# Layer 0's update made token by token in two 512-column products from tile 7 on, and turned on its way through DRAM and VectorE; tile 1's experts ahead of the x transposes

## The chip, the core and the metric

The kernel runs on one core of a Trainium2 chip. A core has five engines that run their own instruction streams and meet at semaphores: TensorE (PE, with its weight loads shown as PEld), VectorE (DVE), ScalarE (ACT), GpSimd (POOL) and SyncE (SP), and 16 DMA engines that the streams' queues feed. The metric is the device time of one execution in microseconds (us). Before the change it is 536.01 us, the median of 3 runs (535.65 to 536.07).

## The reference

Two adapter layers on x of shape (64, 64, 1024) in float32, each added to its input:

```
x = x + Bx @ A[adapter].T        with Bx = x @ B[adapter].T      (rank 16, one adapter of 64 for each sequence)
x = x + x @ W.T + 2 * lora(x)                                     (W: 1024 x 1024)
  logits = x @ Wr.T + 5 * onehot(language)                        (8 experts)
  gates  = softmax of the two highest logits, 0 for the others
  h      = x @ A1[e].T   for all 8 experts, rank 16 each
  lora   = sum over e of gates[e] * h[e] @ B1[e].T
```

## The kernel before, in words

The 64 sequences of 64 tokens are 4096 rows, worked in T = 32 tiles of P = 128 tokens (two sequences, so two adapters, in a tile). The layer-1 weights stay in SBUF, transposed, with the experts' A and the router beside them: 128 + 8 + 1024 = 1160 columns, in three parts of 512, 324 and 324 columns. Each product of float32 numbers is made of three products of rounded halves (hi by hi, lo by hi, hi by lo), so a part takes 24 matmuls for the 8 chunks of 128 inputs (L466).

Tile n on PE, in the order written in the loop over n: in an even n the B products of tiles n+1 and n+2 (`make_bx`, L367); part 0 (24 matmuls of 512 columns: experts' h, logits, first outputs); the layer-0 update of tile n+1 (`add_l0`, L385: eight products of 128 columns, added in PSUM to the transposed x that lies there already); 18 matmuls of part 1; the turn of the gated h (`turn_gated`, L355); 6 more; 12 of part 2; the lora products of parts 0 and 1 (L479); 12 of part 2; its lora product. All engines' orders are written out by hand; there is no scheduler.

The others, in tile n. DVE: after the B products (in an even n) it folds them into bx_t for two tiles (`bx_half_part`, `bx_rest`, L763 to L778), alternating with ACT's copies (L607, L614); then, when part 0 is there, it chooses the two experts and weighs h (L796 to L823); takes the low half of the next tile's x (x_lo); copies the turned gated values (L829); transposes x of tile n+3 from SBUF into PSUM in 32 x 32 blocks (L725), its b (L736) and the a of tile n+2 (L743). ACT: exp for the weights (L629), the high half of the next x (L621), the copy of x of tile n+3 from PSUM for its B products (L596), three copies of the outputs (L638), and the high half of a (L587). POOL subtracts the low half of a (L296) and gathers the adapters' rows of a and b by indirect DMA (L271, L277). SP loads x (four DMAs of 128 KB a tile, L229, in an order that lets 32 x 32 blocks finish the transpose) and stores the outputs (L257).

A wait of an engine stands before the instruction that needs it, and everything behind it on that engine waits too. For example `turn_gated` waits for gate_step, the last of DVE's expert instructions, and `bx_rest` for ACT's pair_ready.

The functions that the diff touches, with the profile's line numbers:

## Time and profile before

| | |
|---|---|
| median of 3 runs | 536.01 us (535.65 to 536.07) |
| the profiled execution | 535.63 us, of which the span from first to last instruction is 533.8 |
| granted TensorE clock | 0.997 of full speed |
| busy: PE, DVE, ACT, POOL | 98%, 61%, 39%, 32% of the span |
| DMA | 60.42 MB, 113 GB/s on average; the SP queue's packets take 24.1% of the 16 engines' span, POOL's 13.8% |

A row of the timeline gives start, duration, engine, line, operation, out<-in by tile names, shape and count; in brackets how long the engine was idle before it and who ended that. Matmuls overlap, so PE's cost is the distance between starts, not the duration. Names of buffers are shown without their number.

### The profile page before, as it was taken

The numbers are of one execution on the slowest core, as the hardware profiler recorded it, in microseconds if no ns is written. First come the engines' busy times: TensorE is split into PE (matmuls) and PEld (weight loads), VectorE is DVE, ScalarE is ACT, GpSimd is POOL, SyncE is SP. The second block draws the span as 40 slices with busy tenths as digits, with TensorE's granted clock in tenths as the row PEclk, the third lists the DMA queues.
The fourth block names the chain that finished last, engine by engine and source line by source line (L and its number), as shares of the span: only waits on it lengthen the run. The fifth ranks groups of instructions, "written<-read, shape, count | busy, mean of one in ns | idle before, by whom it ended". The sixth has DMA issues, their size and how long they took to land.

```text
span 533.8 us, 9378 instructions
## 1 busy us (share of the span) xinstructions
PE 522.1 (98%) x3500; PEld 477.6 (89%) x3500; DVE 325.5 (61%) x829; ACT 210.7 (39%) x493; POOL 173.5 (32%) x162
## 2 busy tenths in 40 slices
PE   6899999999999999999999999999999999999997
PEld 5788899998999999899999989999898999989897
DVE  4888676755567665556765555686555668555321
ACT  4646433425344242524424353442435344343311
POOL 6462322334322343432134342323433222341100
PEclk9999999999999999999999999999999999999999
DMA  8933523444332344333244433324443333421101
GB/s 333 319 100 107 147 89 90 124 129 129 92 117 85 95 128 129 125 94 110 69 120 128 129 112 96 101 79 129 128 126 107 96 100 89 129 88 41 41 40 41
DMA packets 30865, 60.42 MB, mean 113 GB/s; under 512 B 4316, under 2 KB 20060, under 8 KB 30820
## 3 DMA queue, kind: packets, MB, share of 16 engines
q1 hardware_dynamic: 24144, 38.81, 24.1%
q0 software_dynamic: 6656, 20.98, 13.8%
q8 instruction: 28, 0.46, 0.4%
q14 instruction: 17, 0.14, 0.1%
q10 hardware_dynamic: 20, 0.03, 0.0%
HBM read 43.02 MB, written 16.78 MB: 112 GB/s over the span
## 4 chain that ended last, share of the span: by engine, by line
PE 87%; DVE 8%; DMA 2%; ACT 2%; issue 1%; ACTq 0%; DVEq 0%
PE o_bank L466 71%; PE o_bank L479 8%; PE x_bank L385 4%; PE b_bank L367 3%; DVE a_raw L743 1%; DMA b_in<-in_L_cond_B_dram,b_run 1%; DVE x_bank L725 1%; DVE w_lo L700 1%; DVE x_lo L700 1%; PE b_bank L355 1%; ACT bx_pair L614 1%; DMA ids<-in_itok_B_dram 0%; DVE b_raw L736 0%; PE o_bank L455 0%; DVE top_no L803 0%
## 5 line engine op out<-in xcount | busy, mean ns | idle before, releaser
L466 PE MATMUL o_bank<-w_hi,x_hi 128*128 128x512 f32 (+1 forms) x744 | 258.0, 347 | 0.0
L466 PE MATMUL o_bank<-w_hi,x_lo 128*128 128x512 f32 (+1 forms) x744 | 252.5, 339 | 0.0
L466 PE MATMUL o_bank<-w_lo,x_hi 128*128 128x512 f32 (+1 forms) x744 | 251.8, 338 | 0.0
L296 POOL TENSOR_TENSOR a_t<-a_raw,a_t 64x1024 fp32r<-64x1024 f32 x30 | 72.0, 2399 | 283.8 <-ACT a_t L587 283.8
L466 PEld LDWEIGHTS o_bank<-w_hi,x_hi 128*128 128x128 f32 x744 | 140.2, 188 | 12.7 <-issue 3.0
L466 PEld LDWEIGHTS o_bank<-w_hi,x_lo 128*128 128x128 f32 x744 | 139.9, 188 | 10.9
L466 PEld LDWEIGHTS o_bank<-w_lo,x_hi 128*128 128x128 f32 x744 | 140.2, 188 | 10.0
L596 ACT COPY xt<-x_bank 128x512 f32<-128x512 f32 x64 | 37.6, 588 | 122.0 <-DVE x_bank L725 118.9
L725 DVE STREAM_TRANSPOSE x_bank<-x_in 128x512 f32<-128x512 f32 x60 | 67.4, 1168 | 0.0
L271 POOL DMA_INDIRECT a_in<-in_L_cond_A_dram,a_run x64 | 60.9, 951 | 19.2 <-issue 19.2
L743 DVE STREAM_TRANSPOSE a_raw<-a_in 128x1024 f32<-128x1024 f32 x32 | 64.1, 2002 | 0.0
L638 ACT COPY out_sb<-o_bank 128x324 f32<-128x324 f32 (+1 forms) x96 | 39.7, 452 | 59.1 <-PE o_bank L479 59.1
L796 DVE SCALAR_TENSOR_TENSOR logit<-is_lang,o_bank 128x8 f32<-128x8 f32 x32 | 5.1, 160 | 89.5 <-PE o_bank L466 89.5
L629 ACT ACTIVATE expd<-top 128x1 f32<-128x1 f32 x32 | 9.4, 295 | 96.7 <-DVE top L799 96.7
L614 ACT COPY bx_pair<-bx_half 32x128 f32<-32x128 f32 x120 | 35.6, 297 | 23.7 <-DVE bx_half L763 21.5
L700 DVE TENSOR_TENSOR x_lo<-x_bank,x_hi 128x512 fp32r<-128x512 f32 x64 | 40.9, 680 | 0.7 <-ACT x_hi L621 0.7
L277 POOL DMA_INDIRECT b_in<-in_L_cond_B_dram,b_run x32 | 31.9, 997 | 22.6 <-DVE a_t L700 11.8
L385 PEld LDWEIGHTS x_bank<-bx_t,a_t 128*128 128x128 f32 x256 | 33.4, 191 | 2.9 <-issue 0.4
L621 ACT CAST x_hi<-x_bank 128x512 fp32r<-128x512 f32 x64 | 33.8, 579 | 4.2 <-PE x_bank L385 4.2
L771 DVE TENSOR_TENSOR bx_all<-bx_half,bx_pair 128x128 f32<-128x128 f32 x30 | 9.5, 318 | 41.9 <-ACT bx_pair L614 41.9
L587 ACT CAST a_t<-a_raw 128x1024 fp32r<-128x1024 f32 x32 | 33.6, 1048 | 3.0 <-DVE a_raw L743 3.0
L763 DVE TENSOR_TENSOR bx_half<-b_bank,bx_swap 128x128 f32<-128x128 f32 x30 | 8.6, 286 | 40.6 <-ACT bx_swap L607 40.6
(102 smaller groups left out, 483.4 us busy)
## 6 DMA issues: line engine op xcount, KB each, us to landing
out_dram<-out_sb SPq DMA_DIRECT2D x31, 512.0 KB, 2.9
x_in<-in_x_dram SPq DMA_DIRECT2D x120, 128.0 KB, 3.7
w_in<-in_L_cond_W_dram SPq DMA_DIRECT2D x6, 512.0 KB, 8.5
x_in<-in_x_dram SPq DMA_DIRECT2D x2, 512.0 KB, 3.2
out_sb<-in_L_cond_W_dram SPq DMA_DIRECT2D x2, 512.0 KB, 14.6
a_in<-in_L_cond_A_dram,a_run POOLq DMA_INDIRECT x64, 3.5
w_in<-in_L_cond_A_dram SPq DMA_DIRECT2D x1, 512.0 KB, 4.6
b_in<-in_L_cond_B_dram,b_run POOLq DMA_INDIRECT x32, 2.9
```

The costliest lines, as they stand in the source:

```text
L271: pool.indirect_dma_start(a_in[:, m % 2, b, :], None, l0_A_runs, bass.IndirectOffsetOnAxis(ap=a_run[:, m * BPT + b:m * BPT + b + 1], axis= ...
L296: nc.gpsimd.tensor_tensor(lower, a_raw[Q:P, :], lower.bitcast(F32), ALU.subtract).then_inc(a_lo_ready, 1)
L385: mm = pe.matmul(X[m % 2][h][:, c * P:(c + 1) * P], a_t[:, d:d + P], bx_t[:, m % 2, :], start=False, stop=True, skip_group_check=True)
L466: mm = pe.matmul(O[part][:, 0:hi - lo], xs[:, n % 2, c, :], w[:, c, lo:hi], start=(k == 0), stop=(k == K3 - 1), skip_group_check=True)
L479: mm = pe.matmul(O[part][:, skip:hi - lo], gt[:, :], lb[:, lo + skip - NH:hi - NH], start=False, stop=(k == 2), skip_group_check=True)
L596: nc.scalar.copy(xt[:, m % 2, chunks(h), :], bank_chunks(X[m % 2][h])).then_inc(xt_ready, 1)
L614: nc.scalar.copy(bx_pair[q * SQ:(q + 1) * SQ, :], bx_half[o * SQ:(o + 1) * SQ, :]).then_inc(pair_ready, 1)
L621: nc.scalar.copy(x1_hi[:, m % 2, chunks(h), :], bank_chunks(X[m % 2][h])).then_inc(x1_hi_ready, 1)
L638: nc.scalar.copy(out_sb[:, n % 2, lo + skip - NH:hi - NH], O[part][:, skip:hi - lo]).then_inc(out_ready[part], 1)
L700: return nc.vector.tensor_tensor(dst, raw, hi.bitcast(F32), ALU.subtract)
L725: nc.vector.transpose(X[m % 2][h][:, :].rearrange("p (k g i) -> p k g i", k=CB, i=SQ), src[:, chunks(h), :, :]).then_inc(xT_ready, 1)
L743: nc.vector.transpose(a_raw[:, :].rearrange("p (k i f) -> p f k i", k=C, i=SQ), a_in[:, m % 2, :, :].rearrange("p b (f r) -> p f b r", r=R ...
```

## The change

From tile K = 7 on, the update of layer 0 is made the other way round: bx_t is the stationary operand and a the moving one (`make_delta`), so that it comes out as 128 tokens by 1024 columns in two products of 512. It is made two tiles ahead (in tile n for n+2) into the PSUM banks DB, which no x uses any more. It then has to be turned and added to x: ACT copies it to SBUF (`d_copy_part`), SP stores it to a DRAM buffer, waits, and loads it back in the block order of x (`turn_delta`); POOL adds x (`add_delta`), DVE transposes the sum in 32 x 32 blocks within SBUF (`turn_x1_half`), and ACT and DVE take high and low halves from there instead of from PSUM. d_sb, dq and x1_t lie in slots of w_in that are free after the start.

For the B products DVE transposes x straight from SBUF to SBUF (`turn_x_half`, L725 and L596 before), so ACT's copy of x is gone for these tiles. The B products move from even to odd tiles, for n+2 and n+3, from tile 5 on; x_in has four slots, a_raw and a_t two. The turn of the gated values comes after all 24 matmuls of part 1, in every tile. In tile 1 the x transposes of tile 3 go behind the choice of experts. Up to tile 6 the update is as before.

```diff
+    XS = 4
+    K = 7
...
+    d_rows = nc.dram_tensor("d_rows", [2, P, D], F32, kind="Internal").ap()
...
-        x_in = sb("x_in", [P, 2, G, F])
+        x_in = sb("x_in", [P, XS, G, F])
...
-        a_raw = sb("a_raw", [P, D])
+        a_raw = sb("a_raw", [P, 2, D])
         b_raw = sb("b_raw", [P, 2, C, SQ])
-        a_t = sb("a_t", [P, D], F32R)
+        a_t = sb("a_t", [P, 2, D], F32R)
...
+        d_sb = w_in[:, 0, :]
+        dq = w_in[:, 1, :].rearrange("p (g f) -> p g f", g=G)
+        x1_t = w_in[:, 2, :].rearrange("p (k m) -> p k m", k=C)
...
+        DB = X[1]
...
-            return tuple(m for m in (n + 1, n + 2) if n % 2 == 0 and m < T)
+            if n < K - 2:
+                return (n + 1, n + 2) if n % 2 == 0 else ()
+            return tuple(m for m in (n + 2, n + 3) if n % 2 == 1 and m < T)
+
+        def a_tiles(n):
+
+            if n < K - 4:
+                return (n + 2,)
+            if n == K - 4:
+                return (n + 2, n + 3)
+            return tuple(m for m in (n + 3,) if m < T)
...
+        def b_tiles(n):
+
+            if n == 1:
+                return (3, 4)
+            if n < K - 3:
+                return (n + 3,)
+            if n == K - 3:
+                return (n + 3, n + 4)
+            return tuple(m for m in (n + 4,) if m < T)
...
+        def turned(n):
+
+            if n % 2 == 1 or n < K - 3:
+                return ()
+            return tuple(m for m in (n + 3, n + 4) if m < T)
+
+        def old_turned(n):
+
+            return (3, 4) if n == 1 else (n + 3,) if n + 3 < K else ()
+
+        def x_tiles(n):
+
+            if n == K - 5:
+                return (n + 4, n + 5)
+            return tuple(m for m in (n + (4 if n < K - 5 else 5),) if m < T)
 
         def bx_made(n):
 
             return 2 + sum(len(bx_tiles(k)) for k in range(1, n + 1))
...
+        def wait_used(eng, m):
+
+            if m < K:
+                eng.wait_ge(l0_psum, HB * (m + 1))
+            else:
+                eng.wait_ge(d_psum, HB * (m - K + 1))
...
+            def reload_x(m):
+                if m < XS + 2:
+                    sp.wait_ge(x_psum, HB * (m - XS + 1))
+                elif m - XS < K:
+                    sp.wait_ge(xT_ready, HB * (m - XS - 1))
+                else:
+                    sp.wait_ge(x1q_ready, m - XS - K + 1)
+                load_x(sp, m)
+
+            def turn_delta(m):
+                j = m - K
+                sp.wait_ge(d_copied, HB * (j + 1))
+                sp.dma_start(d_rows[j % 2], d_sb).then_inc(d_stored, 16)
+                sp.wait_ge(d_stored, 16 * (j + 1))
+                if j > 0:
+                    sp.wait_ge(x1t_ready, HB * j)
+                rows = d_rows[j % 2].rearrange("(g i) d -> i g d", i=SQ)
+                for c in range(NQ):
+                    sp.dma_start(dq[c * SQ:(c + 1) * SQ, :, :],
+                                 rows[:, :, c * F:(c + 1) * F]).then_inc(dq_loaded, 16)
...
+            for n in range(T):
+                for m in x_tiles(n):
+                    reload_x(m)
+                if K <= n + 2 < T:
+                    turn_delta(n + 2)
+                if n < T - 1:
...
+            def add_delta(m):
+                j = m - K
+                pool.wait_ge(dq_loaded, 16 * NQ * (j + 1))
+                pool.wait_ge(x_loaded[m % XS], x_count(m))
+                nc.gpsimd.tensor_tensor(dq[:, :, :], dq[:, :, :], x_in[:, m % XS, :, :], ALU.add).then_inc(x1q_ready, 1)
...
+            pool.wait_ge(a_lo_ready, 2)
+            reload_b(3)
+            reload_a(3)
+            pool.wait_ge(a_lo_ready, 3)
+            reload_b(4)
+            reload_a(4)
+
+            for m in range(3, T):
+                a_lo_part(m, min(m + (1 if m <= K else 2), T - 1), min(m + 1, T - 1))
+                pool.wait_ge(a_lo_ready, m + 1)
+                if m - 1 >= K:
+                    add_delta(m - 1)
+                    pool.wait_ge(x1q_ready, m - K)
+                if m == K:
+                    reload_b(m + 2)
+                if (m + 2 if m < K else m + 3) < T:
+                    reload_b(m + 2 if m < K else m + 3)
+                if m + 2 < T:
+                    reload_a(m + 2)
+            add_delta(T - 1)
...
-                pe.wait_ge(xt_ready, HB * (m + 1))
+                if m < K:
+                    pe.wait_ge(xt_ready, HB * (m + 1))
+                else:
+                    pe.wait_ge(t1_ready, HB * (m - K + 1))
...
+            def make_delta(m):
+                j = m - K
+                pe.wait_ge(bx_step, bx_count(m + 1))
+                pe.wait_ge(a_lo_ready, m + 1)
+                for h in range(HB):
+                    if j > 0:
+                        pe.wait_ge(d_copied, HB * (j - 1) + h + 1)
+                    pe.matmul(DB[h][:, :], bx_t[:, m % 2, :], a_t[:, m % 2, h * BANK:(h + 1) * BANK],
+                              start=True, stop=True).then_inc(d_psum, 1)
...
-                if n + 1 < T:
+                if n + 1 < K:
                     add_l0(n + 1)
-                make_part(n, 1, 0, 18)
+                if K <= n + 2 < T:
+                    make_delta(n + 2)
+                make_part(n, 1, 0, K3)
                 turn_gated(n)
-                make_part(n, 1, 18, K3)
...
-                if m > 0:
-                    act.wait_ge(l0_psum, HB * m)
-                nc.scalar.copy(a_t[:, :], a_raw[:, :]).then_inc(a_hi_ready, 1)
+                if m > 1:
+                    wait_used(act, m - 2)
+                nc.scalar.copy(a_t[:, m % 2, :], a_raw[:, m % 2, :]).then_inc(a_hi_ready, 1)
...
+                if m < K:
+                    act.wait_ge(l0_psum, HB * m + h + 1)
+                    src = bank_chunks(X[m % 2][h])
+                else:
+                    act.wait_ge(x1t_ready, HB * (m - K) + h + 1)
+                    src = x1_t[:, chunks(h), :]
+                nc.scalar.copy(x1_hi[:, m % 2, chunks(h), :], src).then_inc(x1_hi_ready, 1)
...
+            def d_copy_part(m):
+                j = m - K
+                if j > 0:
+                    act.wait_ge(d_stored, 16 * j)
+                for h in range(HB):
+                    act.wait_ge(d_psum, HB * j + h + 1)
+                    nc.scalar.copy(d_sb[:, h * BANK:(h + 1) * BANK], DB[h][:, :]).then_inc(d_copied, 1)
...
-                    xt_part(3)
+                if n % 2 == 0 and n >= K - 1:
+                    for m in a_tiles(n):
+                        a_hi_part(m)
+                if K <= n + 1 < T:
+                    x1_hi_part(n + 1)
                 exp_part(n)
-                if n + 1 < T:
+                if n + 1 < K:
                     x1_hi_part(n + 1)
-                if n + 3 < T:
-                    xt_part(n + 3)
-                for part in range(NP):
-                    out_part(n, part)
-                if n + 2 < T:
-                    a_hi_part(n + 2)
+                for m in old_turned(n):
+                    xt_part(m)
+                if K <= n + 2 < T:
+                    d_copy_part(n + 2)
+                out_part(n, 0)
+                out_part(n, 1)
+                if n < K - 1 or n % 2 == 1:
+                    for m in a_tiles(n):
+                        a_hi_part(m)
+                out_part(n, 2)
...
+            def turn_x_half(m, h):
+                dve.wait_ge(x_loaded[m % XS], x_count(m))
+                dve.wait_ge(bx_psum, m - 1)
+                src = x_in[:, m % XS, :, :].rearrange("p g (j k) -> p k g j", k=C)
+                nc.vector.transpose(xt[:, m % 2, chunks(h), :].rearrange("p k (g i) -> p k g i", i=SQ),
+                                    src[:, chunks(h), :, :]).then_inc(t1_ready, 1)
+
+            def turn_x1_half(m, h):
+                dve.wait_ge(x1q_ready, m - K + 1)
+                dve.wait_ge(x1_lo_ready, HB * m)
+                src = dq[:, :, :].rearrange("p g (j k) -> p k g j", k=C)
+                nc.vector.transpose(x1_t[:, chunks(h), :].rearrange("p k (g i) -> p k g i", i=SQ),
+                                    src[:, chunks(h), :, :]).then_inc(x1t_ready, 1)
...
-                if m > 0:
-                    dve.wait_ge(a_lo_ready, m)
-                nc.vector.transpose(a_raw[:, :].rearrange("p (k i f) -> p f k i", k=C, i=SQ),
+                if m > 1:
+                    dve.wait_ge(a_lo_ready, m - 1)
+                raw = a_raw[:, m % 2, :]
+                cols = raw.rearrange("p (k i f) -> p f k i", k=C, i=SQ) if m < K else \
+                    raw.rearrange("p (i f) -> p f i", i=SQ)
+                nc.vector.transpose(cols,
                                     a_in[:, m % 2, :, :].rearrange("p b (f r) -> p f b r", r=R)).then_inc(aT_ready, 1)
...
+                turn_again = K <= n + 1 < T
+                if n >= K - 1 and n % 2 == 0:
+                    for m in turned(n)[0:1]:
+                        for h in range(HB):
+                            turn_x_half(m, h)
+                    for m in a_tiles(n):
+                        aT_part(m)
+                tiles = bx_tiles(n)
+                for k, m in enumerate(tiles):
                     bx_half_part(m)
+                    if turn_again:
+                        turn_x1_half(n + 1, k)
                     bx_rest(m)
                 if n == 1:
                     a_lo_part(2)
-                    xT_part(3)
+                if turn_again:
+                    for h in range(len(tiles), HB):
+                        turn_x1_half(n + 1, h)
                 choose_experts(n)
                 weigh_experts(n)
+                for m in old_turned(n)[0:1] if n == 1 else ():
+                    xT_part(m)
                 if n + 1 < T:
                     x1_lo_part(n + 1)
                 gated_t_part(n)
-                if n + 3 < T:
-                    xT_part(n + 3)
-                if n == 1:
-                    bT_part(3)
-                if n + 3 < T:
-                    bT_part(n + 3)
-                if n + 2 < T:
-                    aT_part(n + 2)
+                for m in old_turned(n)[1:] if n == 1 else old_turned(n):
+                    xT_part(m)
+                for m in turned(n)[1:] if n >= K - 1 else turned(n):
+                    for h in range(HB):
+                        turn_x_half(m, h)
+                for m in b_tiles(n):
+                    bT_part(m)
+                if n < K - 1 or n % 2 == 1:
+                    for m in a_tiles(n):
+                        aT_part(m)
```

VectorE in a tile with B products, before (an even tile; bx_half and bx_all make up bx_t for a tile, logit begins the choice of experts):

```order
L763 TENSOR_TENSOR bx_half<-b_bank,bx_swap 128x128 [waits swap_ready]
L771 TENSOR_TENSOR bx_all<-bx_half,bx_pair 128x128 [waits pair_ready,bx_step]
L773 TENSOR_TENSOR bx_own<-bx_all,own 128x128 [waits bx_step]
L775 CAST bx_hi<-bx_own 128x128 [waits bx_step]
L778 SCALAR_TENSOR_TENSOR bx_t<-bx_hi,minus_odd,bx_own 128x128 [waits l0_psum,bx_step]
L763 TENSOR_TENSOR bx_half<-b_bank,bx_swap 128x128 [waits swap_ready]
L771 TENSOR_TENSOR bx_all<-bx_half,bx_pair 128x128 [waits pair_ready,bx_step]
L773 TENSOR_TENSOR bx_own<-bx_all,own 128x128 [waits bx_step]
L775 CAST bx_hi<-bx_own 128x128 [waits bx_step]
L778 SCALAR_TENSOR_TENSOR bx_t<-bx_hi,minus_odd,bx_own 128x128 [waits l0_psum,bx_step]
L796 SCALAR_TENSOR_TENSOR logit<-is_lang,o_bank 128x8 [waits lid_ready,h_psum]
```

The same place after (tile 7, one of the odd tiles; the lines are those of the changed kernel, and w_in<-w_in is a half of the sum turned by `turn_x1_half`):

```order
L915 TENSOR_TENSOR bx_half<-b_bank,bx_swap 128x128 [waits swap_ready]
L874 STREAM_TRANSPOSE w_in<-w_in 128x512 [waits x1_lo_ready,x1q_ready]
L923 TENSOR_TENSOR bx_all<-bx_half,bx_pair 128x128 [waits pair_ready,bx_step]
L925 TENSOR_TENSOR bx_own<-bx_all,own 128x128 [waits bx_step]
L927 CAST bx_hi<-bx_own 128x128 [waits bx_step]
L930 SCALAR_TENSOR_TENSOR bx_t<-bx_hi,minus_odd,bx_own 128x128 [waits d_psum,bx_step]
L915 TENSOR_TENSOR bx_half<-b_bank,bx_swap 128x128 [waits swap_ready]
L874 STREAM_TRANSPOSE w_in<-w_in 128x512 [waits x1_lo_ready,x1q_ready]
L923 TENSOR_TENSOR bx_all<-bx_half,bx_pair 128x128 [waits pair_ready,bx_step]
L925 TENSOR_TENSOR bx_own<-bx_all,own 128x128 [waits bx_step]
L927 CAST bx_hi<-bx_own 128x128 [waits bx_step]
L930 SCALAR_TENSOR_TENSOR bx_t<-bx_hi,minus_odd,bx_own 128x128 [waits d_psum,bx_step]
```

Two half transposes that wait for POOL's sum have come between the steps of bx_t; the logit instruction follows as before.

POOL in two tiles of the middle, before (a_t is the low half of a, the DMAs are the gathers):

```order
L296 TENSOR_TENSOR a_t<-a_raw,a_t 64x1024 [waits b_loaded1,a_lo_ready,a_loaded1,diag_ready,a_hi_ready]
L277 DMA b_in<-in_L_cond_B_dram,b_run 128x256 [waits bT_ready,a_lo_ready]
L271 DMA a_in<-in_L_cond_A_dram,a_run 128x512 [waits aT_ready]
L271 DMA a_in<-in_L_cond_A_dram,a_run 128x512
L296 TENSOR_TENSOR a_t<-a_raw,a_t 64x1024 [waits b_loaded0,a_lo_ready,a_loaded0,diag_ready,a_hi_ready]
```

And after (w_in<-w_in,x_in is the sum of `add_delta`):

```order
L382 TENSOR_TENSOR a_t<-a_raw,a_t 64x1024 [waits b_loaded0,a_lo_ready,a_loaded1,diag_ready,a_hi_ready]
L374 TENSOR_TENSOR w_in<-w_in,x_in 128x1024 [waits x_loaded1,dq_loaded,a_lo_ready]
L353 DMA b_in<-in_L_cond_B_dram,b_run 128x256 [waits bT_ready,x1q_ready]
L347 DMA a_in<-in_L_cond_A_dram,a_run 128x512 [waits aT_ready]
L347 DMA a_in<-in_L_cond_A_dram,a_run 128x512
L382 TENSOR_TENSOR a_t<-a_raw,a_t 64x1024 [waits b_loaded1,a_lo_ready,a_loaded0,diag_ready,a_hi_ready]
```

The sum stands behind the low half of a and ahead of the gathers.

ACT in a tile without B products, before (exp, the high half of x, the copy of x, the outputs, the high half of a):

```order
L629 ACTIVATE expd<-top 128x1 [waits gate_step]
L621 CAST x_hi<-x_bank 128x512 [waits l0_psum,o_psum] x2
L596 COPY xt<-x_bank 128x512 [waits xT_ready,bx_psum] x2
L638 COPY out_sb<-o_bank 128x376 [waits o_psum,out_stored1]
L638 COPY out_sb<-o_bank 128x324 [waits o_psum] x2
L587 CAST a_t<-a_raw 128x1024 [waits l0_psum,aT_ready]
```

And after (an even tile; w_in<-x_bank is the copy of the product):

```order
L701 CAST a_t<-a_raw 128x1024 [waits d_psum,aT_ready]
L740 CAST x_hi<-w_in 128x512 [waits x1t_ready,o_psum] x2
L756 ACTIVATE expd<-top 128x1 [waits gate_step]
L748 COPY w_in<-x_bank 128x512 [waits d_psum,d_stored]
L748 COPY w_in<-x_bank 128x512 [waits d_psum]
L765 COPY out_sb<-o_bank 128x376 [waits o_psum,out_stored0]
L765 COPY out_sb<-o_bank 128x324 [waits o_psum] x2
```

The high half of x has moved ahead of exp, the product's copy stands behind it in place of the copy of x, and a's high half has gone to the front.

## Rows read from the trace of the kernel before

**Rows 1.** The page's busy time of PE: us, share of the span, instructions.
```profile
PE 522.1 (98%) x3500; PEld 477.6 (89%) x3500; DVE 325.5 (61%) x829; ACT 210.7 (39%) x493; POOL 173.5 (32%) x162
```
**Rows 2.** The page's chain that ended last, by engine.
```profile
PE 87%; DVE 8%; DMA 2%; ACT 2%; issue 1%; ACTq 0%; DVEq 0%
```
**Rows 3.** Timeline of PE, tiles 17 to 19 (start us, duration, engine, line, operation).
```profile
296.49 0.40 PE L466 MATMUL o_bank<-w_hi,x_hi 128*128 128x512 f32 x1
...
302.06 1.00 PE L385 MATMUL x_bank<-bx_t,a_t 128*128 128x128 f32 x8
...
302.90 0.36 PE L466 MATMUL o_bank<-w_hi,x_hi 128*128 128x324 f32 x1
...
305.63 0.27 PE L355 MATMUL b_bank<-ident,gated 128*128 128x128 f32 x1
...
312.68 0.50 PE L466 MATMUL o_bank<-w_hi,x_hi 128*128 128x512 f32 x1
...
327.89 0.40 PE L466 MATMUL o_bank<-w_hi,x_hi 128*128 128x512 f32 x1
```
**Rows 4.** Timeline of DVE and ACT in tile 17, same columns.
```profile
302.26 0.16 DVE L796 SCALAR_TENSOR_TENSOR logit<-is_lang,o_bank 128x8 f32<-128x8 f32 x1 [5.53 <-PE o_bank L466]
...
302.67 0.29 ACT L629 ACTIVATE expd<-top 128x1 f32<-128x1 f32 x1 [4.61 <-DVE top L799]
...
302.87 1.05 ACT L621 CAST x_hi<-x_bank 128x512 fp32r<-128x512 f32 x2
...
304.19 0.29 DVE L823 TENSOR_TENSOR gated<-o_bank,gate 128x128 f32<-128x128 f32 x1
...
305.93 0.29 DVE L829 CAST gt_hi<-b_bank 128x128 fp32r<-128x128 f32 x1 [0.26 <-PE b_bank L355]
...
306.47 2.23 DVE L725 STREAM_TRANSPOSE x_bank<-x_in 128x512 f32<-128x512 f32 x2
...
309.18 2.00 DVE L743 STREAM_TRANSPOSE a_raw<-a_in 128x1024 f32<-128x1024 f32 x1
```
**Rows 5.** Timeline of PE in tile 1, around the turn.
```profile
52.84 0.30 PE L466 MATMUL o_bank<-w_hi,x_lo 128*128 128x324 f32 x1
53.94 0.33 PE L355 MATMUL b_bank<-ident,gated 128*128 128x128 f32 x1 [0.80 <-DVE gated L823]
```
**Rows 6.** Timeline of tile 4, with B products: PE's first matmul, then DVE.
```profile
92.79 0.50 PE L466 MATMUL o_bank<-w_hi,x_hi 128*128 128x512 f32 x1
...
93.86 0.29 DVE L763 TENSOR_TENSOR bx_half<-b_bank,bx_swap 128x128 f32<-128x128 f32 x1 [2.57 <-ACT bx_swap L607]
...
96.79 0.28 DVE L763 TENSOR_TENSOR bx_half<-b_bank,bx_swap 128x128 f32<-128x128 f32 x1
98.47 0.29 DVE L771 TENSOR_TENSOR bx_all<-bx_half,bx_pair 128x128 f32<-128x128 f32 x1 [1.40 <-ACT bx_pair L614]
...
99.38 0.35 DVE L778 SCALAR_TENSOR_TENSOR bx_t<-bx_hi,minus_odd,bx_own 128x128 fp32r<-128x128 f32 x1
99.69 0.16 DVE L796 SCALAR_TENSOR_TENSOR logit<-is_lang,o_bank 128x8 f32<-128x8 f32 x1
```
**Rows 7.** SP: four x loads issued alone, landings; stores; four loads behind a store.
```profile
42.16 1.74 SPq L229 DMA_DIRECT2D x_in<-in_x_dram  x4
...
DMA to landing us min/median/max: 2.7/3.1/3.1
...
DMA to landing us min/median/max: 2.6/2.9/4.6
...
DMA to landing us min/median/max: 3.5/3.7/3.8
```
**Rows 8.** Groups by line and the page: POOL's and ACT's operations on 1024 columns.
```profile
L300 POOL TENSOR_TENSOR lb_lo<-lb_t,lb_hi 128x1024 fp32r<-128x1024 f32 x1 | 2.4, 2402 | 0.2 <-ACT lb_hi L581 0.2
L296 POOL TENSOR_TENSOR a_t<-a_raw,a_t 64x1024 fp32r<-64x1024 f32 x30 | 72.0, 2399 | 283.8 <-ACT a_t L587 283.8
L587 ACT CAST a_t<-a_raw 128x1024 fp32r<-128x1024 f32 x32 | 33.6, 1048 | 3.0 <-DVE a_raw L743 3.0
```

57 lines of the change are left out of this document (24 added, 33 removed).

## The prediction

> **What bounds the kernel now.** I read the busy shares first, then the chain of waits, then the timeline tile by tile. TensorE (PE) is busy 98% of the span [rows 1] and holds 87% of the chain that ended last [rows 2]. So the time is a sum of matmul pitches, and nothing on another engine matters until PE waits for it. Tiles come in pairs: from the first matmul of tile 17 to that of tile 18 is 16.19 us, with the B products of two tiles at its end, and from there to tile 18 is 15.21 [rows 3]. All clocks below start at a tile's first 512-column matmul. Part 0 lasts 302.06 - 296.49 = 5.57, the layer-0 update 302.90 - 302.06 = 0.84, and the 18 matmuls of part 1 before the turn of the gated values 2.73, 0.152 each [rows 3]. The granted clock is 0.997 of full on average, so all is priced at full clock.
>
> **What it takes from PE.** Eight 128-column products (0.84) become two of 512. A 512-column product goes every 5.57 / 24 = 0.232 [rows 3], so two are 0.46 and each update gives 0.38 of its 0.84. There are 25 such tiles (7 to 31): 9.5 us. Bounds: 0.38 is the most; if one weight load shows beside each product, as the eight short ones suggest (0.105 each), the gain is 0.2 a tile, 5 us.
>
> The turn moves from after 18 to after 24 matmuls of part 1. It is then due at 5.57 + 0.46 + 24 x 0.152 = 9.66 in a tile with the new product. The experts need 2.22 from the first logit instruction (302.26) to the end of the gated product (304.48) [rows 4], so the logit may start as late as 7.4 without a wait.
>
> Tile 1: its turn starts at 53.94, where the last matmul started at 52.84; with a pitch of 0.15 it loses 0.9 [rows 5]. The pair of x transposes (2.2) that stood ahead of the experts goes behind, and the turn is 0.9 later too: the whole 0.9 goes. Against it, in tile 4 VectorE (DVE) now turns x for tiles 7 and 8 (four half transposes, 4.3) and then both b (1.25) before the B products at 15.2. Its logit is at 6.9 [rows 6]; from logit to the start of the x transposes is 306.47 - 302.26 - 0.26 = 3.95 [rows 4]; end 16.4. By then the first b is there earlier: about 0.8 of waiting, once. These two cancel.
>
> **What it adds off PE: the round trip.** The product of tile m is made in tile m-2 and must be back, turned, in tile m-1. Its steps, counted from the logit start c of tile m-2, since the copy stands behind exp on ScalarE (ACT): exp at +0.41, the next ACT instruction 0.20 later, two copies as long as the two casts, 1.05: +1.66 [rows 4]. SyncE (SP) issues the store: 512 KB land in 2.9 [rows 7]. Four loads of 128 KB: alone on the queue they are issued in 1.74, so the last starts 1.31 after the first, and land 3.1 after issue [rows 7]: 4.4. GpSimd (POOL) adds x over 128 x 1024: 2.40, as for the same shape in L300 [rows 8]. With 0.3 for four hand-overs (0.03 from the turn to the cast in [rows 4]; I take 0.08) that is 1.66 + 2.9 + 4.4 + 2.4 + 0.3 = 11.7.
>
> On the two legs in memory the Trainium skill ("DMA: Bandwidth & Descriptors", Anatomy of one DMA, for GpSimd's path) has about 2.0 us plus bytes over 436 GB/s. That would be 3.2 for the store and 1.31 + 2.3 for the loads, an estimate from that page, 0.5 less in sum than the rows; the stall below would be 0.6 a pair instead of 1.1. The rows decide.
>
> **Where it is awaited.** In an odd tile the turn of x1 sits on DVE between bx_half and bx_all, for both tiles of the pair, and the whole of bx_t, logit and gate stands behind it. Let x be the time in the odd tile at which POOL's sum is there. A half transpose is 1.1 (2.23 for two [rows 4]). Then bx_all to the end of bx_t is 1.30, the next bx_half starts 0.08 before that, bx_all follows 1.68 later (the second half transpose, 0.29 + 1.1, fits beside the pair copies), and the logit 1.22 after [rows 6]. So c = x + 0.1 + 1.1 + 1.30 - 0.08 + 1.68 + 1.22 = x + 5.3, gated = x + 7.6, and PE waits x + 7.6 - 9.66 = x - 2.05. (bx_t for the product itself is ready at x + 2.5, due at 5.57: no wait until x = 3.1.) Without any lateness bx_half is at 1.07, and c at 6.9, as in [rows 6].
>
> In an even tile DVE first turns x and a, then both x1 halves, then the logit: c = x' + 2.15, at least 5.77.
>
> The even tile's x'. By the round trip: odd c + 11.7 - (15.21 - 0.38 + wait) = x + 5.3 + 11.7 - 14.83 - x + 2.05 = 4.2. But POOL runs the low half of a for the next tile ahead of the sum, and that comes late: from the logit to the end of a's transpose is 311.18 - 302.26 = 8.92, less the x transposes that have moved away (2.13) and less 0.26 of waiting: 6.5 [rows 4]; ACT's cast 1.05, POOL's subtraction 2.40, the sum 2.40 [rows 8], hand-overs 0.15: 12.5, so x' = 5.0. That decides. c = 7.15; exp waits some 0.15 for the x1 casts now ahead of it; gated at 9.5, just in time (0.1 lost at most).
>
> Then x = 7.15 + 0.15 + 11.7 - (16.19 - 0.38) = 3.15, and the odd tile waits 3.15 - 2.05 = 1.1. The wait is put into the round trip's own clock, so it neither grows nor heals: 1.2 a pair with the even tile's 0.1, in some 11.5 pairs (tiles 8 to 30): 13.8 us. Everything else fits: bx's x transposes for tile n+4 end at about 14.2 in an even tile, due at 14.8; ACT loses the xt copies and gains the product's; the x loads on SP wait for the same sum, at 5.0, and are issued before the store at 9.
>
> **Sum**, against the profiled execution (535.63, span 533.8 and 1.8 around it; median of the runs 0.4 more): 535.6 - 9.5 - 0.9 + 0.8 + 13.8 + 0.4 = 540.2; I say 540.5. The wait moves one for one with the round trip and with POOL's path, so 0.1 us on them is 1.2 us on the result. A measurement of this kernel tells 0.2%, 1.1 us, from no change.
>
> **Rivals.**
> A, the forecast: the round trip is about 1 us too long for the odd tile. 536 to 547. For it: every term is a row. Against: two of them hang on 0.1 us.
> B, it fits, and the kernel is faster. Mechanism: the loads find an idle queue and land at the low rows, 2.6 for the store and 1.31 + 2.7 for the loads [rows 7], 0.7 less, and DVE's SBUF transposes (1.0 for 512 columns at the rate of a's 2.00 [rows 4]) bring POOL's subtraction forward a little. The wait falls to 0.4 a pair: 535.6 - 9.6 + 4.6 + 0.4 = 531. It decides from x below 2.8 (a wait of 0.8 a pair is break-even). The page's rule above points this way.
> C, contention. In the even tile POOL issues the gathers of a and b right after its sum, from 5.3 to 9, SP the x loads from 5, and the store at 9 runs into them. If the loads take 3.7, as behind a store, and the store 3.4, between its median and 4.6 [rows 7], the trip is 1.1 longer, x = 4.25, bx_t is late too, and the wait is 2.3 a pair: 535.6 - 9.6 + 26.5 + 0.4 = 553. Against it: 2.9 is the stores' median.
>
> **Chances.** A 0.55, B 0.28, C 0.17. Faster by over 0.2%: B less its upper edge and A's lowest, 0.28. Within: 0.08. Slower: 0.64. The range reaches over B and nearly to C: 529 to 554; A's own is 536 to 547.
>
> **What would show it.** PE's list of waits: the turn (b_bank from gated) some 11 times in odd tiles, 1 us each, by A; hardly at all by B; with the 512-column product waiting for bx_t by C. DVE's first half transpose of w_in in an odd tile starts near 3.2 (A), under 2.6 (B), over 4 (C); in an even tile near 5.0, released by POOL. POOL's sum in an even tile starts as its own subtraction ends (A) or as the loads land. The two products start 0.23 apart and part 1 0.46 after part 0; 0.6 or more would break the first term. A pair of tiles is 31.40 - 0.76 + 1.2 = 31.8 long. I am wrong if the sum is awaited by loads in both tiles, or if PE waits somewhere that I priced at nothing: the B products for the x transposes, or part 0 for x_lo.

## The result, and the profile after

The changed kernel takes 559.45 us (557.22 to 560.41), the kernel before 536.04 on the same chip: a ratio of 1.0428, 95% interval 1.0413 to 1.0444. It is slower, as forecast, but by 23.4 us instead of 4.5, and outside the range of 529 to 554. The profiled execution took 559.42, its span is 557.6.

Busy time (us, share of the span, instructions) of the kernel after, beside [rows 1]:
```profile
PE 521.3 (93%) x3350; PEld 463.0 (83%) x3350; DVE 381.9 (68%) x879; ACT 215.2 (39%) x493; POOL 233.4 (42%) x187
```
PE fell from 98% to 93%: it now waits. Its list of waits (us in total, times, longest) says for whom:
```profile
PE x_bank L499 <- DVE bx_t L930: 12.4, 13, 1.6
PE b_bank L455 <- DVE gated L975: 11.3, 25, 0.7
...
PE b_bank L470 <- DVE b_raw L885: 1.2, 1, 1.2
```
Both of the first two stand behind the turn of x1: once at the new product, once at the turn of the gated values. The timeline of PE, tiles 16 to 18, answers to [rows 3]:
```profile
295.52 0.40 PE L579 MATMUL o_bank<-w_hi,x_hi 128*128 128x512 f32 x1
...
301.09 0.63 PE L499 MATMUL x_bank<-a_t,bx_t 128*128 128x512 f32 x2
...
305.50 0.33 PE L455 MATMUL b_bank<-ident,gated 128*128 128x128 f32 x1 [0.21 <-DVE gated L975]
...
310.74 1.08 PE L470 MATMUL b_bank<-xt,b_raw 128*32 128x128 f32 x32
311.75 0.50 PE L579 MATMUL o_bank<-w_hi,x_hi 128*128 128x512 f32 x1
...
317.78 0.73 PE L499 MATMUL x_bank<-a_t,bx_t 128*128 128x512 f32 x2 [0.18 <-DVE bx_t L930]
...
322.77 0.33 PE L455 MATMUL b_bank<-ident,gated 128*128 128x128 f32 x1 [0.69 <-DVE gated L975]
...
327.90 0.40 PE L579 MATMUL o_bank<-w_hi,x_hi 128*128 128x512 f32 x1
```
The even tile 16 lasts 16.23, the odd tile 17 16.15; over tiles 8 to 27 an even one has 16.2 on average and an odd one 16.9. Without a wait they would last 15.8 and 14.8 (the pair of before, 31.4, less twice 0.38 and with the B products in the even tile). The products themselves are as forecast: part 0 ends at 301.09, and part 1 starts 0.46 later. What is late stands on VectorE, GpSimd and SyncE. First DVE in tiles 16 and 17, answering to [rows 4, 6]:
```profile
300.74 2.29 DVE L874 STREAM_TRANSPOSE w_in<-w_in 128x512 f32<-128x512 f32 x2 [2.05 <-POOL w_in L374]
302.94 0.13 DVE L948 SCALAR_TENSOR_TENSOR logit<-is_lang,o_bank 128x8 f32<-128x8 f32 x1
...
312.46 0.29 DVE L915 TENSOR_TENSOR bx_half<-b_bank,bx_swap 128x128 f32<-128x128 f32 x1 [2.52 <-ACT bx_swap L721]
315.39 1.19 DVE L874 STREAM_TRANSPOSE w_in<-w_in 128x512 f32<-128x512 f32 x1 [2.63 <-POOL w_in L374]
316.50 0.25 DVE L923 TENSOR_TENSOR bx_all<-bx_half,bx_pair 128x128 f32<-128x128 f32 x1
...
320.50 0.16 DVE L948 SCALAR_TENSOR_TENSOR logit<-is_lang,o_bank 128x8 f32<-128x8 f32 x1
```
Times within a tile are counted from its first matmul. In the odd tile 17 DVE has bx_half at 0.7 and then stands for 2.63 us, until 3.64, for POOL's sum. The prediction's x, the time at which this sum is there in an odd tile, is 4.35 on average over tiles 9 to 27 (the logit at 9.5), where 3.15 was forecast. In the even tile the sum is there at 5.2 (forecast 5.0), and the logit at 7.42 (7.15). So the one that is late is the trip that starts in an even tile. POOL and SP in the same tiles, beside [rows 7, 8]:
```profile
295.80 2.42 POOL L382 TENSOR_TENSOR a_t<-a_raw,a_t 64x1024 fp32r<-64x1024 f32 x1 [9.04 <-DMA w_in<-d_rows]
298.30 2.41 POOL L374 TENSOR_TENSOR w_in<-w_in,x_in 128x1024 f32<-128x1024 f32 x1
300.98 0.96 POOL L353 DMA_INDIRECT b_in<-in_L_cond_B_dram,b_run  x1 [0.27 <-POOL w_in L374]
302.24 0.94 POOL L347 DMA_INDIRECT a_in<-in_L_cond_A_dram,a_run  x1 [0.30 <-issue]
303.49 0.95 POOL L347 DMA_INDIRECT a_in<-in_L_cond_A_dram,a_run  x1 [0.31 <-issue]
...
312.95 2.40 POOL L374 TENSOR_TENSOR w_in<-w_in,x_in 128x1024 f32<-128x1024 f32 x1 [3.16 <-issue]
```
```profile
304.92 0.34 SPq L312 DMA_DIRECT2D d_rows<-w_in  x1
308.43 1.73 SPq L318 DMA_DIRECT2D w_in<-d_rows  x4
...
322.18 0.34 SPq L312 DMA_DIRECT2D d_rows<-w_in  x1
325.29 1.73 SPq L318 DMA_DIRECT2D w_in<-d_rows  x4
```
From the store's issue to the first load, which waits for its landing, are 3.51 us in tile 16 and 3.11 in tile 17; over tiles 8 to 28 it is 3.98 on average in the even tiles (3.0 to 4.84) and 2.79 in the odd. What differs is the traffic beside it. Per stretch of these two stores (length; busy time of PE, PEld, DVE, ACT, POOL; clock; DMA share; GB/s):
```profile
304.90:308.40 3.50, 3.29 (x22) 3.03 (x21) 3.40 (x9) 0.16 (x1) 1.02 (x1) 1.00 0.78 287
322.20:325.30 3.10, 2.53 (x17) 2.53 (x18) 3.01 (x8) 0.00 (x0) 0.00 (x0) 1.00 0.42 169
```
In the even tile the gathers of a and b that POOL issued from 300.98 on are still moving: 0.48 MB of their packets start within the store of tile 16, none within that of tile 17.

### The profile page after: what moved, and what is told of

Read it like the earlier page. It is cut to its first block and busy times, and to the rows that moved or that the text cites. A ratio compares the mean times of both kernels' runs of the same rounds, so it can differ in the third digit from the quotient of the medians.

```text
span 557.6 us, 9375 instructions
## 1 busy us (share of the span) xinstructions
PE 521.3 (93%) x3350; PEld 463.0 (83%) x3350; DVE 381.9 (68%) x879; ACT 215.2 (39%) x493; POOL 233.4 (42%) x187
## 5 line engine op out<-in xcount | busy, mean ns | idle before, releaser
L579 PEld LDWEIGHTS o_bank<-w_hi,x_lo 128*128 128x128 f32 x744 | 139.9, 188 | 10.9
L874 DVE STREAM_TRANSPOSE w_in<-w_in 128x512 f32<-128x512 f32 x50 | 58.3, 1187 | 73.1 <-POOL w_in L374 73.0
L374 POOL TENSOR_TENSOR w_in<-w_in,x_in 128x1024 f32<-128x1024 f32 x25 | 60.1, 2403 | 60.7 <-issue 49.7
L867 DVE STREAM_TRANSPOSE xt<-x_in 128x512 f32<-128x512 f32 x50 | 56.4, 1172 | 0.0
L740 ACT CAST x_hi<-w_in 128x512 fp32r<-128x512 f32 x50 | 29.9, 620 | 42.5 <-DVE w_in L874 42.2
L835 DVE TENSOR_TENSOR x_lo<-w_in,x_hi 128x512 fp32r<-128x512 f32 x50 | 32.1, 683 | 0.0
L592 PE MATMUL o_bank<-lb_lo,gt_hi 128*128 128x324 f32 (+1 forms) x96 | 30.8, 321 | 0.0
L592 PE MATMUL o_bank<-lb_hi,gt_lo 128*128 128x324 f32 (+1 forms) x96 | 30.6, 319 | 0.0
L592 PE MATMUL o_bank<-lb_hi,gt_hi 128*128 128x324 f32 (+1 forms) x96 | 30.6, 318 | 0.0
## 6 DMA issues: line engine op xcount, KB each, us to landing
out_sb<-in_L_cond_W_dram SPq DMA_DIRECT2D x2, 512.0 KB, 14.8
```

The lines of the kernel that those rows point to most:

```text
L374: nc.gpsimd.tensor_tensor(dq[:, :, :], dq[:, :, :], x_in[:, m % XS, :, :], ALU.add).then_inc(x1q_ready, 1)
L579: mm = pe.matmul(O[part][:, 0:hi - lo], xs[:, n % 2, c, :], w[:, c, lo:hi], start=(k == 0), stop=(k == K3 - 1), skip_group_check=True)
L592: mm = pe.matmul(O[part][:, skip:hi - lo], gt[:, :], lb[:, lo + skip - NH:hi - NH], start=False, stop=(k == 2), skip_group_check=True)
L835: return nc.vector.tensor_tensor(dst, raw, hi.bitcast(F32), ALU.subtract)
L867: nc.vector.transpose(xt[:, m % 2, chunks(h), :].rearrange("p k (g i) -> p k g i", i=SQ), src[:, chunks(h), :, :]).then_inc(t1_ready, 1)
L874: nc.vector.transpose(x1_t[:, chunks(h), :].rearrange("p k (g i) -> p k g i", i=SQ), src[:, chunks(h), :, :]).then_inc(x1t_ready, 1)
```

## The experiments

Eighteen kernels, each against the kernel before on its own chip (medians of 535.9 to 536.4 there). Two kernels that are compared with each other often ran on different chips, and the kernel before differs by up to 0.6 us between those. In the diffs, "..." stands for lines left out. The names of theories are those of the expectations.

**Three that take a piece off the round trip.** First, smaller gathers. From tile 9 on they fetch 64 B a partition, so the adapters' numbers are left out:
```diff
-                        a_in[:, m % 2, b, :], None, l0_A_runs,
+                        a_in[:, m % 2, b, :] if m < K + 2 else a_in[:, m % 2, b, 0:R], None,
+                        l0_A_runs if m < K + 2 else l0_A_bits,
...
-                    b_in[:, m % 2, :], None, l0_B_runs,
+                    b_in[:, m % 2, :] if m < K + 2 else b_in[:, m % 2, 0:R], None,
+                    l0_B_runs if m < K + 2 else l0_B_bits,
```


> The gathers of a and b bring 64 bytes a partition instead of 1 or 2 KB from tile 9 on (most of the adapters' numbers are left out); their number, their place and their waits stay. Theory G (the gathers' bytes hold up the store of the product in the even tiles, where it lands in 3.0 to 4.8 us against 2.7 in the odd ones): the even stores land in about 2.7, POOL's sum in the odd tiles ends some 1.3 us earlier, at about 3.1 instead of 4.4, and the odd tiles shrink from 16.9 to about 15.8: 11 x 1.2 = 13 us, 546 in all. Rival X (the x loads on the same queue hold it up): even stores stay near 4, 559. Rival H (a longer time for the store is a property of the even tile, whatever else moves): 559 too.

Measured 546.69 us, ratio 1.0178 (1.0135 to 1.0221). The stores (us from issue to landing, min/median/max) after, then here:
```profile
DMA to landing us min/median/max: 2.7/3.1/4.8
```
```profile
DMA to landing us min/median/max: 2.7/2.7/3.3
```
The even store is at 2.82 and odd tiles are 15.3 long. The gathers' bytes held up the store: shown. But four even tiles grew to 17.5 to 19.8, for a reason that only later runs made clear, and an odd tile behind a long even one has its sum the sooner: x is 2.25 on average, but about 3.1 (2.8 to 3.5) in the seven odd tiles from 7 to 27 behind an even one of usual length. That is the forecast's 3.15, with a store close to the forecast's 2.9. So the total's agreement with the 546 that was expected is in part luck. DVE and POOL in tile 8:
```profile
170.03 3.46 DVE L839 TENSOR_TENSOR x_lo<-w_in,x_hi 128x512 fp32r<-128x512 f32 x2
...
170.57 2.37 POOL L386 TENSOR_TENSOR a_t<-a_raw,a_t 64x1024 fp32r<-64x1024 f32 x1 [1.46 <-DMA a_in<-in_L_cond_A_dram,a_run]
```
The two halves of x_lo last 1.28 elsewhere, and here they end 0.5 behind POOL's subtraction. PE waits 6.6 us in all for what stands behind x_lo in the four long tiles.

Second, SP issues x's loads behind the round trip instead of ahead of it:
```diff
-                for m in x_tiles(n):
-                    reload_x(m)
+                if n < K:
+                    for m in x_tiles(n):
+                        reload_x(m)
                 if K <= n + 2 < T:
                     turn_delta(n + 2)
+                if n >= K:
+                    for m in x_tiles(n):
+                        reload_x(m)
```


> SP issues the x loads of a tile behind the product's store and loads instead of ahead of them. Theory G: the even stores stay at 3.5 to 4.5 and the time at 559, within 2 us either way. Rival X (x loads hold up the store): even stores 2.7 to 3.0, 546.

Measured 555.6 us, 1.0347 (1.0319 to 1.0376). The even store is 3.60 instead of 3.98: x's loads are a small part of the same contention. The time lies under the 557 to 561 that theory G gave and far over the 546 of theory X.

Third, in even tiles VectorE does the low half of a, so that POOL comes to its sum earlier:
```diff
+                if m > K and m % 2 == 0:
+                    landed(min(m + 2, T - 1), min(m + 1, T - 1))
+                else:
...
+                    if K < n + 2 < T:
+                        dve.wait_ge(a_lo_ready, n + 2)
+                        a_lo_part(n + 2)
```


> The low half of a for even tiles is subtracted by VectorE, in its idle time before the turn of x1 in the even tile (1.2 us), instead of by POOL ahead of its sum. Theory P (POOL's sum in the even tile starts as its own subtraction ends, which alone sets it at 5.2): the sum ends at about 3.9, released by the loads; the even logit starts at 6.1 instead of 7.4, the even tile loses its wait of 0.4, and the odd tile, whose product left 1.3 earlier, waits 1.3 less: 1.7 a pair, 12 pairs, 20 us: 540. Rival R (the round trip was just behind the subtraction anyway): the sum at 5.0, 557. Rival G2 (the gathers come as much earlier as the store and still cover it): part of the gain stays out, 545.

Measured 554.0 us, 1.0338 (1.0313 to 1.0363): a miss (540 was expected). The even tile's own wait went (15.8): the sum behind POOL's subtraction was what it waited for. The odd tile stayed at 16.9: x is 4.36, as before, since the product leaves 0.45 earlier in an even tile that is 0.4 shorter. POOL's sum, 2.40 in the changed kernel, lasts longer when it starts inside VectorE's subtraction:
```profile
295.00 1.22 DVE L838 TENSOR_TENSOR a_t<-a_raw,a_t 64x1024 fp32r<-64x1024 f32 x1
...
295.29 3.20 POOL L374 TENSOR_TENSOR w_in<-w_in,x_in 128x1024 f32<-128x1024 f32 x1 [10.26 <-DMA w_in<-d_rows]
```

**The order on ScalarE.** The product's copy goes ahead of exp and of the second cast:
```diff
+                early = K <= n + 1 < T and K <= n + 2 < T
+                if early:
+                    x1_hi_half(n + 1, 0)
+                    d_copy_part(n + 2)
...
                 exp_part(n)
+                if early:
+                    x1_hi_half(n + 1, 1)
```


> ScalarE copies the product right behind the first high half of x1 and ahead of exp and the second high half. The copy in the even tile ends at about 8.3 instead of 9.4. If the store then lands as long after its issue as now (4.1), the odd sum comes 1.1 earlier and the odd tile's wait falls by 1.1: 12 us, 547; exp is 0.3 to 0.5 later, which gives 3 of it back: 550. Theory G says more: the store starts deeper in the gathers, which end when they did, and takes 0.5 to 1 longer, so that half of it is gone: 553 to 556. A rival that counts only the order of the copies has 547.

Measured 550.12 us, 1.0252 (1.0235 to 1.027). The even copy ends at 8.12 instead of 9.38, but the store then takes 4.57: starting earlier, it meets more of the gathers. Of 1.26 us won on the copy x got 0.35 (4.00). The time fell by 9 us all the same, more than theory G had (553 to 556): by the tile lengths 4.8 in tiles 8 to 27 and the rest in tiles 5, 7 and 29.

**The turn awaited later.** The turn of x1 moves behind gated, and the x transposes for later tiles take its place beside bx:
```diff
-                    if turn_again:
-                        turn_x1_half(n + 1, k)
+                    if n % 2 == 1 and K - 2 <= n < T - 4:
+                        turn_x_half(n + 4, k)
...
+                if turn_again:
+                    turn_x1_half(n + 1, 0)
+                    gated_t_part(n)
+                    turn_x1_half(n + 1, 1)
+                    x1_lo_part(n + 1)
```


> The half transposes of x1 change places with those of x: x of a later tile is turned in the two gaps between bx_half and bx_all and ahead of the even tile's logit, and x1 is turned after the experts' gate; ScalarE takes exp and the product's copy first. The round trip, the gathers and POOL's order stay. Theory S (the slowdown is that bx_t, logit and gate stand behind POOL's sum on VectorE, not the length of the round trip): PE's waits for bx_t and for gated go away, tile lengths 15.8 and 14.8, and the 2.4 a pair come back: 559 - 28 = 531, with the 5 us of tiles 4 and 5 still lost. Rival L (the trip is too long wherever it is awaited, and part 0 then waits for x_lo): 550 or more. A second rival: VectorE's x_lo, now with two operands in SBUF, meets POOL's subtraction and takes up to 3.5 instead of 1.3, as once in the run with small gathers: 533 to 540.

Measured 537.48 us (534.01 to 539.72), 1.0024 (1.0000 to 1.0048): 22 us of the 23.4 are gone. ScalarE's order moved with the turn, exp and the product's copy ahead of the casts of a and x1, so that the even copy ends at 7.4 instead of 9.4. But the trip as a whole is not what got shorter: the stores are slower still (median 4.8, since they run into more of the gathers), and the sum in the odd tile ends at 6.3, 2 us later than in the changed kernel. It costs nothing there, since its turn starts only at 9.9. PE's waits:
```profile
PE b_bank L455 <- DVE gated L975: 4.5, 8, 0.7
...
PE x_bank L499 <- DVE bx_t L930: 1.4, 2, 1.0
```
So the stall was the place of the wait, not the length of the trip alone. But 531 was expected; the time lies in the 533 to 540 of the second rival, which had its mechanism right (VectorE's operations meet GpSimd's) and the instruction wrong: x_lo keeps its time here, others do not, as shown below.

**The passage.** In tiles 2 to 6 the gathers and casts are ordered so that tile 4 has one cast of a ahead of bx instead of two:
```diff
-                if m == K:
+                if m == K - 2:
                     reload_b(m + 2)
...
+                if n == K - 3:
+                    a_hi_part(K - 1)
...
-                    for m in a_tiles(n):
+                    for m in a_tiles(n)[0:1]:
                         a_hi_part(m)
```


> As the run with the late turn of x1, and the passage from the old to the new way is spread: x of tile 7 is turned in tile 4's gaps, b of tile 8 is gathered with that of tile 7, and ScalarE's cast of a of tile 6 stands behind the B products' copies of tile 4 instead of ahead of them. Theory S with the passage as a cost of its own (19.2 and 17.4 for tiles 4 and 5 where 16.2 and 15.7 would do): 4 us less than the run with the late turn, 527. Rival (those 5 us are PE's work, not waiting): no difference.

Measured 535.65 us, 0.9981 (0.9953 to 1.0009); 527 was expected, and the 1.8 us less than the late turn's are not clear of the noise (the intervals overlap). Tile 4 fell from 19.15 to 16.32, tile 5 grew from 17.15 to 18.04: PE waits there 2.2 us for bx_all, which lasts 1.96 beside POOL's subtraction.

**The same kernel with the new product from no tile on** (`K = 99`), and **from tile 19 on** (`K = 19`):

> The changed kernel with the tile from which the new product is used set beyond the last: what is left of the change is four x slots, two a slots, the turn of the gated values after 24 matmuls and tile 1's experts ahead of its x transposes. Predicted: the 0.9 of tile 1, 535.2. Rival (the second a slot or the later turn costs or saves something in every tile): off by 2 us or more.

> The new product from tile 19 on instead of 7, all else as in the changed kernel. If the cost is 5 us once for the passage and 2.4 - 0.76 = 1.7 for each pair behind it, six pairs fewer give 10 us: 549. Rival (nearly all of it lies in the passage): 557. Rival (it is all in the pairs, the passage costs nothing): 546.

Measured 535.95, 0.9998 (0.9988 to 1.0007), and 546.94, 1.0199 (1.0182 to 1.0216). Without the new product nothing is gained: tile 1 is 0.98 shorter, and the head (all ahead of tile 0's first matmul) is 0.7 and tiles 2 and 3 0.5 longer. With it from tile 19 the passage lies in tiles 16 and 17 (19.0 and 16.5). Its time is nearer to the rival's 546 (a passage that costs nothing) than to the 549 of the sum, but the passage is there in the tile lengths. Against the kernel from tile 7 on it has 12 tiles less of the product and 12.5 us less of time, so a pair costs 2.1 net of its gain (1.7 by the tile lengths of the kernel after).

**What was left of the late turn.** In its trace five odd tiles (7, 9, 13, 19 and 23) are 0.5 to 2.2 us over 14.8. In one of them, tile 19, DVE and POOL:
```profile
336.13 2.50 DVE L930 SCALAR_TENSOR_TENSOR bx_t<-bx_hi,minus_odd,bx_own 128x128 fp32r<-128x128 f32 x1
...
336.08 2.40 POOL L374 TENSOR_TENSOR w_in<-w_in,x_in 128x1024 f32<-128x1024 f32 x1 [1.53 <-issue]
```
bx_t lasts 0.35 elsewhere; it started 0.05 behind POOL's sum and ended 0.15 behind its end. In even tiles the cast of top_no is held up too (some 1.1 instead of 0.17), which costs nothing, since the experts start early enough there. The next two runs were meant to part the two engines:
```diff
                 pool.wait_ge(x_loaded[m % XS], x_count(m))
+                if m % 2 == 1:
+                    pool.wait_ge(bx_step, bx_count(m + 1))
```


> The late turn of the run before (537.5 us), and in the odd tiles GpSimd's sum of update and x starts only once the first tile's bx_t of that tile is written; nothing else moves. In the late turn's trace the five odd tiles that lasted 0.5 to 2 us over 14.8 all have a VectorE operation with two operands in SBUF (bx_all, bx_own, bx_t) that lasted 0.8 to 2.5 us instead of 0.3 and ended with GpSimd's sum or subtraction. Theory S (VectorE's operations on two SBUF operands stand still while GpSimd's tensor_tensor runs, and that is what is left of the stall): bx_all, bx_own and bx_t of the first chain last 0.3 us in the odd tiles, PE's waits for bx_t in the odd tiles from 11 on go, tile 9 stays long in part (there it is GpSimd's subtraction that collides), the time falls by 3 to 6 us, to 532 to 534, and its spread falls too. Theory T (the odd tiles are long because the round trip through DRAM is late, and the slow operations lie beside waits anyway): the sum ends up to 0.7 us later than before, so nothing is gained: 537 to 540.

> All that helped, together: the late turn and the earlier passage (535.7 us), x's loads behind the round trip on SyncE's queue, GpSimd's sum in odd tiles behind the first bx_t, and its subtraction for tile 6 behind tile 5's first bx_t. Theory S: odd tiles at 14.8 to 15.2 us, tile 5 at 16.5 instead of 18.04 (the second bx_all there lasts under 1 us instead of 1.96), the time 527 to 531, faster than the kernel before. Theory T: 534 to 537, no difference.

The first gave 536.45 us (534.41 to 539.51), 1.0023 (1.0007 to 1.004), and says nothing on either theory: the sum made in an odd tile is that of the even tile behind it, so this condition held sums back that no bx stands beside, and the run is a repeat of the late turn. The second gave 569.98 us, 1.0644 (1.0625 to 1.0662), a miss of 40 us. The same slip is in it and cost nothing; two other parts did. The subtraction that was held back is tile 6's, and tile 7's, which the product in tile 5 needs, stands behind it on POOL: tile 5 is 28.0 long, and PE waits 7.8 us in it for POOL's subtraction. And x's loads behind the trip come too late once the x transposes stand beside bx, as VectorE's waits say:
```profile
DVE xt L877 <- DMA x_in<-in_x_dram: 60.9, 20, 4.1
```

Next, POOL's two passes in four instructions of a quarter each, alone, and with the passage (the wait in that kernel is again the one that is always met):
```diff
-                nc.gpsimd.tensor_tensor(dq[:, :, :], dq[:, :, :], x_in[:, m % XS, :, :], ALU.add).then_inc(x1q_ready, 1)
+                for g in range(G):
+                    add = nc.gpsimd.tensor_tensor(dq[:, g, :], dq[:, g, :], x_in[:, m % XS, g, :], ALU.add)
+                add.then_inc(x1q_ready, 1)
```


> The late turn (537.5 us, 535.7 in its profiled execution) with each of GpSimd's two passes, the sum of update and x and the lower half of a, written as four instructions on a quarter of the columns each (0.60 us by 2.40/4, and a start each, so 2.4 to 3.0 us for the four). Theory S1 (VectorE's operation stands still until the GpSimd instruction that runs beside it ends, and gets in before the next one): no bx_all, bx_own, bx_hi or bx_t over 1.0 us where up to 2.5 us stood, odd tiles from 11 on 14.8 to 15.0 us long, 531 to 534 us. Theory S2 (the two engines share something by the time both are busy, instruction or no instruction): the stretched operations last as long as before or take part of it away from each other, 536 to 539. Theory T (the odd tiles are long for another reason): 537 to 540, and the sum ends later by the starts.

> The late turn and the earlier passage (535.7 us), with the sum behind the first bx_t in odd tiles and both GpSimd passes in quarters; x's loads stay ahead of the round trip. Theory S1: tile 5 at 16.6 to 17.2 us instead of 18.0, odd tiles at 14.8 to 15.0, 528 to 531 us, faster than the kernel before. Theory S2: 534 to 537. Theory T: 535 to 538.

Measured 539.64, 1.0063 (1.0049 to 1.0076), and 539.42, 1.0069 (1.0055 to 1.0083). The mechanism is S1: no operation of DVE's, the transposes apart, is stretched beyond 0.9. The time is not (531 to 534 and 528 to 531 were expected): the four quarters take 2.85 instead of 2.40, and now three or four operations in a row wait some 0.5 each (bx_own is 0.71 in the median of all tiles), so the odd tiles are 15.6 to 15.7 on average and the even ones 15.9.

**The size of the collisions, and two ways round them.** The passage with the sum's wait (always met, so a repeat of the passage's kernel); then, to size the collisions, the late turn with POOL's sum and subtraction on a few columns (the rest of x and of a's lower half is left out of the numbers):
```diff
-                nc.gpsimd.tensor_tensor(dq[:, :, :], dq[:, :, :], x_in[:, m % XS, :, :], ALU.add).then_inc(x1q_ready, 1)
+                nc.gpsimd.tensor_tensor(dq[:, :, 0:8], dq[:, :, 0:8], x_in[:, m % XS, :, 0:8], ALU.add).then_inc(x1q_ready, 1)
...
-                lower = a_t[Q:P, m % 2, :]
...
+                cols = slice(0, D if m <= K else Q // 2)
+                lower = a_t[Q:P, m % 2, cols]
```


> The late turn, the earlier passage and GpSimd's sum behind the first bx_t in odd tiles, each of which has run, x's loads ahead of the round trip and GpSimd's passes whole. By the sizes measured one at a time (passage -1.8, the sum's place -1.0 of 537.5): 534.7. If the collision of GpSimd's subtraction for tile 7 with tile 5's second bx_all (1.96 us) stays, tile 5 stays at 18.0 and all of it is 534 to 536; a ratio whose interval lies under 1.000 is what would make it a version faster than the kernel before.

> The late turn (537.5 us) with GpSimd's sum and, from tile 8 on, its subtraction done on 8 columns of each of four rows and on 32 columns alone, so that neither lasts over 0.3 us; the rest of x and of the lower half of a is left out of the numbers. If the collisions of VectorE's operations with GpSimd's are what is left of the stall (theory S), every odd tile from 9 on lasts 14.8 to 15.0 us, bx_all, bx_own, bx_hi and bx_t last 0.2 to 0.35 us each, and the time is 530 to 532, of which tiles 1 to 8 keep their 5 us of passage. If the odd tiles wait for the round trip (theory T), they get 2.4 us of it back as well, so this run alone would not part the two; but then the sum's end would have to lie behind the turn's start in the late turn's own trace, where it lies 1.4 to 2.8 us ahead of it. If neither, 536 to 538.

Measured 536.32, 0.999 (0.9973 to 1.0006), and 529.08 (528.98 to 529.15), 0.9862 (0.9848 to 0.9876), a little under the 530 to 532 expected. First matmuls of tiles 17, 18 and 19 in the latter:
```profile
297.58 0.50 PE L580 MATMUL o_bank<-w_hi,x_hi 128*128 128x512 f32 x1
...
312.38 0.40 PE L580 MATMUL o_bank<-w_hi,x_hi 128*128 128x512 f32 x1
...
328.17 0.50 PE L580 MATMUL o_bank<-w_hi,x_hi 128*128 128x512 f32 x1
```
14.80 and 15.79, and so for every pair from tile 8 to 27, without an exception. The collisions were the rest of the late turn's time, 8.4 us, and of its spread of 5.7 us from run to run all but 0.2. The late turn's profiled execution (535.71) says the same: what its odd tiles from 5 on last over those of this run comes to 6.7 us, and 535.7 less 6.7 is 529. GpSimd's shorter passes also end earlier; that is not what won, since in the late turn's trace the sums end 1.3 us or more before their turn starts.

Then all of the work again, with the sum on VectorE right behind gated, and x's loads between the update's store and its loads; alone and with the passage:
```diff
                 if turn_again:
+                    add_delta(n + 1)
+                    gated_t_part(n)
                     turn_x1_half(n + 1, 0)
-                    gated_t_part(n)
                     turn_x1_half(n + 1, 1)
```


> The late turn (537.5 us) with the sum of update and x moved from GpSimd to VectorE, right behind gated and ahead of the turn; SyncE issues x's loads between the update's store and its loads, since x's buffer is now given back later. VectorE gets 1.25 us more per tile (1.22 for the subtraction on 128x1024 in the third run), GpSimd's pass of 2.40 us goes. Theory S: bx_all, bx_own, bx_hi, bx_t and the cast of top_no stand still only beside the subtraction that is left, so most odd tiles last 14.8 us, and the time is 530 to 534. If VectorE, which in the even tiles has no idle time ahead of logit, is the new bound, logit comes 0.3 to 1.2 us later there, even tiles last 16 to 16.5 us, and the time is 536 to 542.

> The same with the earlier passage (1.8 us less for the late turn). Theory S: 528 to 532 us, faster than the kernel before by about 1%. If VectorE is the new bound: 534 to 540.

Measured 531.42, 0.9909 (0.9895 to 0.9923), and 531.02 (528.9 to 532.14), 0.9897 (0.988 to 0.9915): both are faster than the kernel before, by 0.9 and 1.0%, with intervals wholly below 1. The passage's part in the second is not clear of the noise. Busy time of the second:
```profile
PE 515.9 (98%) x3350; PEld 465.3 (88%) x3350; DVE 410.8 (78%) x904; ACT 212.5 (40%) x493; POOL 182.8 (35%) x162
```
Odd tiles are 14.80, even ones 16.0: the 0.2 is b's transpose, which ends at 295.44 where the B products start at 295.45:
```profile
294.74 0.70 DVE L894 STREAM_TRANSPOSE b_raw<-b_in 128x256 f32<-128x256 f32 x1
```
PE is at 98% again, for 1.22 us more of VectorE per tile.

The last two put the wait of e9 on the right sums, behind the first bx_t of the odd tile and behind the second (`m + 3` for `m + 2`):
```diff
+                if m % 2 == 0 and m + 1 < T:
+                    pool.wait_ge(bx_step, bx_count(m + 2))
```


> The late turn (537.5 us) with GpSimd's sum in odd tiles behind the first bx_t, this time in the right tiles: in e9 the condition named the tiles by the sum's number, which is odd in even tiles, where no bx is made, so the wait there was always met and that run was a repeat of the late turn. Now the sum starts no earlier than 3.7 us into the odd tile and ends by 6.2. Theory S: no operation of the first chain is stretched by the sum any more, the second bx_all by at most 1.2 us, odd tiles 14.8 to 15.2 on average, 532 to 535 us. If the second chain loses what the first wins: 536 to 538.

> The same with the sum behind the second bx_t of the tile, from 6.7 us on, until 9.1, when the turn is due at 8.9 to 9.2. Theory S: both chains at their own speed, but the cast of top_no, 0.6 us behind the logit, stands until the sum ends (up to 1.5 us), and gated comes at about 10.3 where it is due at 9.6: odd tiles 15.3 to 15.7, 536 to 539 us. If that cast is not held up: 530 to 532.

The first: 531.9 us (530.78 to 532.81), 0.9921 (0.9907 to 0.9934), 0.8% faster than the kernel before with all of the work done. One wait more made the late turn 5.6 us faster. No sum touches the first chain any more (what is left there is POOL's subtraction, beside the first bx_all of tiles 9, 19 and 23, which are 0.5 to 1.2 us long for it), and the second loses 0.84 once, which has room:
```profile
303.92 1.13 DVE L925 TENSOR_TENSOR bx_all<-bx_half,bx_pair 128x128 f32<-128x128 f32 x1 [0.24 <-ACT bx_pair L730]
```
```profile
302.49 2.40 POOL L376 TENSOR_TENSOR w_in<-w_in,x_in 128x1024 f32<-128x1024 f32 x1 [1.82 <-DVE bx_t L932]
```
The second: 543.25 us (541.82 to 546.85), 1.0144 (1.0119 to 1.0168), worse than the 536 to 539 expected. The sum touches neither chain from tile 7 to 27, but it meets the experts, and in one odd tile after another a cast of two numbers per partition stands 2.00 us:
```profile
312.69 2.00 DVE L957 CAST top_no<-top_at 128x2 f32<-128x2 uint32 x1
```
```profile
312.28 2.39 POOL L376 TENSOR_TENSOR w_in<-w_in,x_in 128x1024 f32<-128x1024 f32 x1 [6.39 <-DVE bx_t L932]
```
PE's waits for gated are 10.9 us in 15 places there, and most odd tiles are 15.66 long. The same pass, started 2.0 to 4.9 us into the odd tile as its loads land, from 3.8 on, or from 6.7 on, thus makes 537, 532 and 543 us.

## Why the prediction was wrong

Right: two 512-column products take 0.46, the turn is due at 9.6, tile 1 is 0.97 shorter, even tiles get their sum at 5.2 (forecast 5.0) behind POOL's own subtraction, as A said, and the kernel is slower. Of the signs given, those of rival C came out: DVE's first half transpose in an odd tile starts at 4.4 (over 4), and the 512-column product waits for bx_t, 12.4 us in 13 tiles. C had been given the least chance, 0.17. What was priced at nothing and hidden stayed hidden: the run with short GpSimd passes has 30.60 a pair, 31.40 less twice 0.40.

Wrong were three sizes. By stretches of the two profiled executions, after minus before, in us:

| stretch | forecast | measured |
|---|---|---|
| to tile 1's end | -0.9 | -0.5 |
| tiles 2 and 3 | 0 | +0.5 |
| tiles 4 and 5, the passage | +0.4 | +5.2 |
| tiles 6 and 7 | +0.4 | +2.3 |
| tiles 8 to 27, ten pairs | +4.4 | +17.1 |
| tiles 28 to the end | 0 | -0.6 |

1. **The round trip's store, the failed step** ("SyncE issues the store: 512 KB land in 2.9"). 2.9 is the median of stores that ran beside SP's own traffic [rows 7]. This one starts at 9.4 in the even tile, into the gathers that POOL issues from 5.3 on, which C had listed and A priced at nothing; it takes 3.98. With it x is 4.35 instead of 3.15, and the odd tile loses 2.1 instead of 1.1. The even one loses 0.4 instead of 0.1, which is not the store's doing: its sum is 0.2 late and gated ends at 9.9 instead of 9.5. Together a pair costs 2.46 less its gain of 0.76, 17.1 over ten. Smaller gathers bring the store to 2.8 and x to about 3.1 behind even tiles of usual length, the forecast's value. This is rival C's mechanism at close to its price (2.3 a pair, 553), from the store alone: the loads took 2.9, not 3.7. The reason given against C, the median, was no reason: in the trace of before no gather packet starts within any store, and here 0.44 to 0.49 MB of them do in each of the even tiles 14 to 20.
2. **The passage** (+0.8, said to cancel against tile 1). The working followed VectorE through tile 4 and left out that two transposes of a on VectorE (2.0 each, in tile 3 and into tile 4) and ScalarE's two casts of a behind them (1.05 each) stand ahead of bx_swap there, so that bx_half is at 3.3 instead of 1.07:
```profile
92.15 1.06 ACT L701 CAST a_t<-a_raw 128x1024 fp32r<-128x1024 f32 x1 [1.13 <-DVE a_raw L895]
94.08 1.05 ACT L701 CAST a_t<-a_raw 128x1024 fp32r<-128x1024 f32 x1 [0.87 <-DVE a_raw L895]
...
95.48 0.55 ACT L721 COPY bx_swap<-b_bank 64x128 f32<-64x128 f32 x2
```
PE then waits in tile 4 for bx_t (0.5), gated (0.5) and b (1.2). The earlier passage takes 2.8 of tile 4's excess away; it moves the second cast, x of tile 7 and b at once, so it confirms the order as the cause and does not part the three. Another 1.0 us of the passage's 5.2 is tile 5's: in it one bx_all stands 1.28 beside POOL's subtraction, and in the first four runs, where it lasts 0.29, tile 5 is 16.4 long instead of 17.4.
3. **Tile 1.** Its 0.97 is there, but tiles 2 and 3 give 0.5 of it back, in the kernel without the new product too, which the prediction had at nothing. The rest went into the head and tile 0. The head lasts 22.5 to 23.5 us in the profiled executions of the changed kernel and its variants, 22.4 in the one of before, so its 0.1 or 0.7 can't be told from that spread, and no run shows why it varies.

1.3 us per pair more than forecast come to 13, the passage to 5, tile 7 and the rest to 2: about the 19 between 540.5 and 559.4.

## What to carry to other kernels

Price a new transfer by what moves in its own stretch, not by the median of its kind: list every DMA of other queues that is in flight at its start. When a long trip is awaited, look first for a later place to wait: moving one transpose, with ScalarE's order behind it, won 22 us, where the runs that took a piece off the trip or moved its start won 4 to 13. And before giving GpSimd a pass over SBUF, look at what VectorE runs beside it with two operands from SBUF, or as a copy: each such instruction that started inside the pass stood until its end, so place the pass by a wait where it meets transposes or operations on PSUM.

## What the runs showed of the hardware

VectorE's instruction stands still while GpSimd's tensor_tensor runs, if both of its inputs are in SBUF (bx_all 0.29 to 2.53, bx_own 0.29 to 2.44, bx_t 0.35 to 2.52, x_lo 0.68 to 2.9) or if it is a cast from SBUF to SBUF (bx_hi 0.23 to 2.42; top_no, on 2 columns, 0.17 to 2.40). In the twenty traces all 297 of these that started within such a pass, more than 0.4 us ahead of its end, ended 0.02 to 0.16 us after it (x_lo 0.55). Transposes and operations with an input in PSUM (bx_half 0.29, logit 0.16, gated 0.29) beside the same passes keep their time. The other way round, GpSimd's sum started inside VectorE's subtraction takes 3.20 instead of 2.40. A gather's issue is stretched as well, 1.71 instead of 0.95, when it starts inside VectorE's sum (in the runs with the sum on VectorE alone):
```profile
288.54 1.22 DVE L884 TENSOR_TENSOR w_in<-w_in,x_in 128x1024 f32<-128x1024 f32 x1
```
```profile
288.86 1.71 POOL L353 DMA_INDIRECT a_in<-in_L_cond_A_dram,a_run  x1 [0.30 <-issue]
```
The Trainium skill ("SBUF — State Buffer", Who interferes with whom) says that a VectorE instruction with two SBUF inputs contends with a GpSimd instruction that reads SBUF, and that whoever issues first decides who is held up. The trace agrees on both. The kernel before has a single stretched operation, the same cast in tile 0, where it could have been seen ahead of the change:
```profile
30.98 1.96 DVE L803 CAST top_no<-top_at 128x2 f32<-128x2 uint32 x1
```
```profile
30.50 2.40 POOL L300 TENSOR_TENSOR lb_lo<-lb_t,lb_hi 128x1024 fp32r<-128x1024 f32 x1 [0.20 <-ACT lb_hi L581]
```
The changed kernel has one more (bx_all 1.28 in tile 5): the others came as the stall was mended.

A 512 KB store of the product lands in 2.6 to 3.3 us with no gather packet beside it (122 of 124 stores of all runs; two took 3.9), and in 3.4 to 7.0 with 0.4 to 0.7 MB of them beside it (218 stores). In the kernel before, stores of the outputs without a gather packet beside them took up to 4.6.
